# Spreading the gates of a transformer layer over the partitions: one transfer a layer, or one for each batch element

### What is the reference?

```python
mod = silu(c) @ w_mod + b_mod
sh_msa, sc_msa, g_msa, sh_mlp, sc_mlp, g_mlp = split(mod, 6, axis=-1)   # one row of 288 per batch element
h = modulate(ln(x), sh_msa, sc_msa)
...
attn = softmax(einsum('bhqd,bhkd->bhqk', q, k) * hd ** -0.5)            # 16 heads of 18
o = (attn @ v) @ w_proj + b_proj
x = x + g_msa[:, None, :] * o
xn = modulate(ln(x), sh_mlp, sc_mlp)
moe = mlp(xn)
x = x + g_mlp[:, None, :] * moe
```

### Which lines change?

The spread of a layer's gates becomes four transfers of 288 KB, one for each batch element: the first where the one transfer was (last group of the first unit), the other three in the second group of the second, third and fourth unit, each behind the stores of that group and ahead of a part of the expert's weights, if there is one, and of the next load of heads. VectorE waits for the gates of a unit before that unit's first gating instead of once a layer.

```diff
-            def spread_gates(l):
+            def spread_gates(l, b):
                 sp.wait_ge(s_gate_out, 16 * (l + 1))
-                sp.dma_start(gates[:, :, :, :].rearrange("p b i n -> p (b i n)"),
-                             gate_rows[l].rearrange("b n -> (b n)").partition_broadcast(P)).then_inc(s_gates, 16)
+                sp.dma_start(gates[:, b, :, :].rearrange("p i n -> p (i n)"), gate_rows[l][b].partition_broadcast(P)).then_inc(s_gates, 16)
...
                 if u == 0 and g == 2:
                     store_gates(l)
                 if u == 0 and g == 3:
-                    spread_gates(l)
+                    spread_gates(l, 0)
+                if u and g == 1:
+                    spread_gates(l, u)
                 if u in (1, 2):
                     load_expert_part(l, NG * (u - 1) + g)
...
                 bank = filled(dve, l, "P", u, t)
-                if u == 0 and t == 0:
-                    dve.wait_ge(s_gates, 16 * (l + 1))
+                if t == 0:
+                    dve.wait_ge(s_gates, 16 * (B * l + u + 1))
```

### Where does the old version spend its time?

One profiled execution on the slowest core, in us unless ns is written; L12 is line 12 of the kernel. 1 busy time (PEld: TensorE's weight loads), 2 busy tenths in 40 slices (PEclk: granted clock), 3 DMA queues, 4 the chain that ended last, 5 costly groups with the idle time before them and its releaser, 6 DMA issues.

```text
span 2217.7 us, 27232 instructions
## 1 busy us (share of the span) xinstructions
PE 2026.1 (91%) x9818; PEld 988.1 (45%) x9818; DVE 1127.3 (51%) x3339; ACT 707.3 (32%) x1244; POOL 302.6 (14%) x385
## 2 busy tenths in 40 slices
PE   6899999999999999999867878798999899899999
PEld 2233343555555656555533333233556223333555
DVE  2676665226666756532346646573212676675201
ACT  1354556221011011011113544455211355556120
POOL 2012121100000000000032122211110012121100
PEclk8899999999999999999978989899999899999999
DMA  6244331221200100100031241331211044341000
GB/s 201 77 122 133 100 103 49 93 60 33 74 1 3 52 1 1 37 6 1 1 112 62 68 130 58 119 89 35 76 63 49 17 137 133 98 123 44 21 11 22
DMA packets 139204, 144.94 MB, mean 65 GB/s; under 512 B 22927, under 2 KB 125427, under 8 KB 137919
## 3 DMA queue, kind: packets, MB, share of 16 engines
q1 hardware_dynamic: 138351, 142.62, 21.5%
q10 hardware_dynamic: 720, 0.59, 0.1%
HBM read 96.77 MB, written 45.31 MB: 64 GB/s over the span
## 4 chain that ended last, share of the span: by engine, by line
PE 73%; DVE 9%; DMA 6%; issue 6%; ACT 2%; POOL 2%; SPq 1%; ACTq 0%; DVEq 0%; POOLq 0%
PE ps L2216 18%; PE ps L2183 16%; PE ps L1989 6%; PE ps L1965 5%; PE ps L1974 5%; DVE mx L1143 4%; PE ps L1999 4%; PE ps L1907 3%; PE ps L2190 3%; PE ps L1881 2%; DMA q_parts<-arena 2%; DMA arena<-arena 2%; DMA arena<-q_parts 1%; PE ps L1911 1%; PE ps L1859 1%
## 5 line engine op out<-in xcount | busy, mean ns | idle before, releaser
L1143 DVE TENSOR_REDUCE mx<-ps 128x1 f32<-128x512 f32 x768 | 502.9, 684 | 307.2 <-PE ps L1965 304.7
L986 ACT ACTIVATE arena<-ps 128x512 f32<-128x512 f32 x768 | 431.3, 600 | 463.2 <-PE ps L1974 460.7
L1965 PE MATMUL ps<-arena 108*128 108x512 bf16 x768 | 309.4, 406 | 57.3 <-DVE mx L1143 38.8
L1974 PE MATMUL ps<-arena 111*128 111x512 bf16 x768 | 300.3, 397 | 27.8 <-DMA arena<-arena 14.0
L2216 PE MATMUL ps<-w_a,arena 128*128 128x288 f32 x1152 | 288.1, 408 | 0.2 <-PE ps L1859 0.2
L2183 PE MATMUL ps<-h2T,w_a 128*128 128x512 f32 x576 | 265.1, 602 | 2.8 <-issue 2.3
L2216 PEld LDWEIGHTS ps<-w_a,arena 128*128 128x128 f32 x1152 | 215.9, 190 | 66.7 <-issue 9.9
L1989 PE MATMUL ps<-arena 128*32 128x512 f32 x1536 | 213.8, 630 | 2.1 <-ACT arena L986 2.1
L1056 ACT ACTIVATE arena<-ps,w_a 128x512 f32<-128x512 f32 x144 | 88.4, 689 | 355.8 <-PE ps L2190 355.8
L1974 PEld LDWEIGHTS ps<-arena 111*128 111x128 bf16 x768 | 74.8, 99 | 246.0 <-ACT arena L986 117.0
L1965 PEld LDWEIGHTS ps<-arena 108*128 108x128 bf16 x768 | 75.7, 99 | 206.3 <-DVE mx L1143 152.5
(11 more groups left out here) (216 smaller groups left out, 1877.7 us busy)
## 6 DMA issues: line engine op xcount, KB each, us to landing
arena<-k_parts SPq DMA_DIRECT2D x48, 432.0 KB
arena<-q_parts SPq DMA_DIRECT2D x48, 432.0 KB
arena<-inverse_sums SPq DMA_DIRECT2D x48, 256.0 KB
q_parts<-arena SPq DMA_DIRECT2D x24, 384.0 KB, 2.9
k_parts<-arena SPq DMA_DIRECT2D x24, 384.0 KB, 3.5
q_parts<-arena SPq DMA_DIRECT2D x24, 256.0 KB, 3.7
k_parts<-arena SPq DMA_DIRECT2D x24, 256.0 KB, 3.6
arena<-in_w_skew SPq DMA_DIRECT2D x8, 576.0 KB, 4.7
```

The source lines that it names most:

```text
L986: nc.scalar.activation(pT[:, step % 2, j * N:(j + 1) * N], ps[:, k % 3, :], ACT.Exp, scale=SCALE).then_inc(exp_done, 1)
L1143: v.tensor_reduce(m[:, t * G + j:t * G + j + 1], psM[:, k % 2, :], AX_X, ALU.max).then_inc(max_done, 1)
L1965: mmul(psM[:, k % 2, :], qT[n % RING][0:KM, j, t * P:(t + 1) * P], kT[n % RING][0:KM, j, :], start=True, stop=True).then_inc(max_mm, 1)
L1974: mmul(ps[:, k % 3, :], kT[n % RING][0:KS, j, kb * P:(kb + 1) * P], qT[n % RING][0:KS, j, :], start=True, stop=True).then_inc(s_mm, 1)
```

### How long did it take before?

| | before |
|---|---|
| median of 3 runs | 2215.23 us (2207.61 to 2218.3) |
| the profiled execution: its time / its span | 2219.53 / 2217.7 us |
| PE busy | 2026.1 us, 91% of the span |
| DVE busy | 1127.3 us, 51% |
| ACT busy | 707.3 us, 32% |
| POOL busy | 302.6 us, 14% |
| DMA moved | 144.94 MB, 65 GB/s mean |

### What did the forecast say?

The prediction took TensorE to set the pace in attention. From 2215.2 us it took 5 us of removed waits and added 1 us for the new transfers, giving 2211 us, range 2203 to 2219 us.

### Faster or slower?

Change in run time: -0.39%.

| | before | after |
|---|---|---|
| median of 20 runs | 2217.24 us | 2210.18 us |
| ratio | | 0.9961, 95% interval 0.9949 to 0.9973 |
| span of the profiled execution | 2217.7 us | 2203.1 us |

Faster by 0.4%: 7.1 us by the medians, 6 to 11 us by the interval of the ratio. The two profiled spans differ by twice that, 14.6 us, so the gain must not be read from them alone.

The account below looks back on a forecast made before the run.

Parts of the forecast that it names:

- Only waits of TensorE for a transfer can pay: In attention TensorE is busy 91% of the span, so only its waits for transfers count: 6.9 us exposed in all.
- About 5 us removed: Of 6.9 us of TensorE's waits behind the spreads in L0, L2 and L3, about 5 us were taken as removed.
- A quarter of the bytes left there: At each layer's old spread place, a quarter of the 1152 KB remains, given as the reason for about 5 us removed.
- Nine added transfers cost about 1 us: Beside stores and expert weights, each takes 0.5 us of issuing and 2.4 us of transfer; a few lengthen waits, together 1 us.
- The strong case for slower: Each added transfer delays the heads by 2.9 us and TensorE stands still: 26 us, less 5, about 2236 us; slower had 0.05.

### Why was the prediction right, and which terms were mis-sized?

**The main cause.** The change defuses a meeting of transfers in layer L2. There the transfer of the maxima (12 KB, ScalarE's queue) is issued at 1273.01 us, 0.04 us behind the 1152 KB spread of the gates, and TensorE can't go on without it. Before the change it lands after 8.46 us, TensorE waits 4.8 us and then works 6.8 us at the lower clock; after it, it lands after 5.53 us, TensorE waits 1.8 us and no stretch at the lower clock begins at this wait. In L0 and L3 the maxima go out 2.0 us ahead of the spread, and there is no such meeting. With the four transfers in L2 alone the ratio was 0.9975 (0.9959 to 0.9991), with them in L0 and L3 alone 0.9992 (0.9975 to 1.0008), and with L2's transfer left whole but moved behind the next load of heads 0.9971 (0.9954 to 0.9987). The full change measured 0.9961 (0.9949 to 0.9973).

**The time itself: right in part by luck.** The forecast was 2211 us and the median is 2210.18 us. But the forecast took 4 us off 2215.2 us, the median of three runs, and the measured gain is 7.1 us off 2217.24 us, the median of twenty: a start that was 2 us low hid a gain that was 3 us small.

**"Only waits of TensorE for a transfer can pay": right.** The forecast took three such waits, 1.2 us in L0, 4.8 in L2 and 0.9 in L3, together 6.9 us, and these are the places that moved, L2 above all.

**"About 5 us removed": right in sum, wrong in its parts.** The waits themselves did shrink by 1.2 + 3.0 + 0.9 = 5.1 us. But in L0 and L3 TensorE came to the next wait earlier (in both, 0.5 us for VectorE that weren't there before), so that only 0.5 and 0.2 us of the 2.1 us were kept at the end of the stretch. In L2 5.7 us were kept in place of 3.0, since the forecast had no term for the clock: behind the long wait it was 0.51 for 7 us, and the same eight matmuls that took 1.00 us after the change had taken 1.86. That missing term is some 2.7 us between these two traces. It varies: with four transfers in L0 and L3 alone, where L2 still had its long wait, of 4.5 us, the lower clock lasted 3.4 us and not 6.8, and against that trace the change keeps 4.0 us in L2, 1.3 us over the 2.7 us by which the wait is shorter. It is the one term found that lifts the gain above the 4 us that were forecast; the measured 7.1 us by the medians (6 to 11 by the interval) are not resolved further.

**"A quarter of the bytes left there" as the reason: only a part.** With all four pieces issued at the old place, the bytes unchanged, the wait in L2 already fell from 4.8 to 2.9 us and the ratio was 0.9977 (0.9963 to 0.9991). So the cutting itself is one part of the gain, and the bytes in flight, from 2.9 to the 1.8 us of the change, the other. Cut into four by partitions, with packets of 9216 bytes as before the change, the wait was 6.2 us in one trace. So the number of transfers isn't what helps, and the packets' length is the likelier reason (9216 bytes, 0.54 us each, against 2304 bytes, 0.12 to 0.19 us), though not a shown one, since the cut by partitions made the packets themselves slower, 0.72 us each.

**"Nine added transfers cost about 1 us": not contradicted, not measured by itself.** The forecast put each at 2.4 us of transfer, a quarter of 9.6 us; the twelve pieces took 5.3 to 6.8 us from issue to landing, so a time in proportion to the bytes was the wrong size. It didn't matter, because TensorE waits for no transfer in the 10 us behind the issue of any of the nine. The forecast looked for waits in L2 at 1312 us, which was one group early: the first added transfer went out there at 1321.5 us after the change, which is near 1333 us in the trace before. Outside the three places behind the layers' first spreads, TensorE's waits for transfers in the three attention parts were 14.8 us before and 12.3 us after; they rose by 0.8 us in L0 and by 0.3 us in L3, and in L2, where they fell, they also differ by some microseconds between runs. The strong case for slower, in which TensorE stands still 2.9 us for each of the nine, shows nowhere. VectorE's new waits cost nothing visible: its waits ahead of the gating were 58.2 us for the projection's matmuls in both traces.

**The profiled pair overstates it.** The spans differ by 14.6 us, of which 2.4 us arose before the first spread and 6.4 us at the three places behind the spreads; the ratio of the runs is the measure.

### What carries over to other kernels?

A large transfer that is only needed later can still set the pace, when a small one on which the critical engine waits is issued beside it: look in the trace for what else is issued in the same microsecond, in other queues too. Moving the large transfer by a few microseconds in one layer (ratio 0.9971) bought as much as splitting it there (0.9975). A split that shortened its packets helped, and one that kept them long did not, in the one trace there is of it. A wait of some microseconds on TensorE is to be priced with the clock behind it, by the granted clock of the next stretch.

### What did the runs show of the hardware?

- A 12 KB transfer on ScalarE's queue, whose last packet comes 1.6 us after the issue (the median of 48 such transfers before the change), took 7.9 us beside a 256 KB and a 1152 KB transfer of SyncE's queue. In the seven kernels profiled, which differ in how the larger transfer is cut and when it is issued, its first packet started within 0.5 us of the end of the 256 KB transfer. In the four of them with all 1152 KB issued beside it, packets of these were still to come.
- The Trainium skill ("DMA: Bandwidth & Descriptors", section "Queues, rings and completion order") says that a DMA engine goes round the queues and works off a whole packet, several descriptors, of one before it turns to the next. What this text calls a packet is one record of the profile's packet list. The traces agree in so far as the small transfer of the maxima starts when the 256 KB one of SyncE's queue, issued 0.6 us ahead of it, is done (5.5 and 5.2 us after the maxima's issue before the change, 4.4 and 4.0 after it). They don't show what bounds such a share.
- With the same 1152 KB cut by partitions into four, its packets were slower in the one trace there is, 0.72 us against 0.54, and the loads of heads behind it took 12.91 us in L0 and 14.62 us in L3, against 9.34 and 9.06 us. The reason stays open.
- At the maxima of L2 the granted clock fell to the lower level at the waits of 2.9, 4.5, 4.8 and 6.2 us, for 3.4 to 6.8 us, and did not at those of 0.9, 1.8 and 2.2 us, one trace each. This is no rule: after the change it fell at 1292.7 us for 3.4 us, at waits of TensorE for VectorE of 2.0 and 1.0 us. Whether it falls in every execution can't be told from one profile of each kernel.
